# LoRA product of the last stage as three products of rounded and remainder halves, and one buffer for the inverse sums

## The edit

`b_lora` is loaded into `f_sb`, and split once into `b_lora_hi` (ScalarE, tile 0) and `b_lora_lo` (GpSimd, tile 0). `hw_t` becomes one rounded buffer, written by ScalarE, and one remainder buffer, written by VectorE between the dense evacuation and the attention norms of the next tile. TensorE does nine LoRA products where there were three, with the transpose of `hw` twelve products ahead of the end of the base product and no longer eight. The inverse sums have one buffer, and a load of it waits for the divide of the tile before.

```diff
--- before.py
+++ after.py
@@ -726,9 +726,10 @@
         sem = lambda name: ctx.enter_context(nc.semaphore(name))
         self.o_in, self.inv_dram = o_in, inv_dram
         self.o = [sb(f"ctx_t{i}", [P, KC, P]) for i in range(2)]
-        self.inv = [sb(f"inv{i}", [P, KC, P]) for i in range(2)]
+        self.inv = sb("inv", [P, KC, P])
+        self.b_lora_lo = ctx.enter_context(nc.sbuf_tensor("b_lora_lo", [P, HID], F32R))
         self.o_loaded = [sem(f"o_loaded{i}") for i in range(2)]
-        self.inv_loaded = [sem(f"inv_loaded{i}") for i in range(2)]
+        self.inv_loaded = sem("inv_loaded")
         self.sums = sb("sums_sb", [P, TG])
         self.sums_in, self.inverted, self.inverse_kept = sem("sums_in"), sem("inverted"), sem("inverse_kept")
 
@@ -754,10 +755,12 @@
         cols = slice(t * P, (t + 1) * P)
         sp.dma_start(self.o[i][:], self.o_in[bass.ds(n * GROUPS, GROUPS), :, cols].rearrange("g p s -> p g s")
                      ).then_inc(self.o_loaded[i], 16)
+        if n * TPG + t > 0:
+            sp.wait_ge(self.divided, n * TPG + t)
         for h in range(QPG):
-            sp.dma_start(self.inv[i][h * HD:(h + 1) * HD],
+            sp.dma_start(self.inv[h * HD:(h + 1) * HD],
                          self.inv_dram[bass.ds(n * GROUPS, GROUPS), h, cols].partition_broadcast(HD)
-                         ).then_inc(self.inv_loaded[i], 16)
+                         ).then_inc(self.inv_loaded, 16)
 
 
     def divide(self, dve, n, t):
@@ -765,8 +768,8 @@
         n, t = n + t // TPG, t % TPG
         i = t % 2
         dve.wait_ge(self.o_loaded[i], (n * 2 + t // 2 + 1) * 16)
-        dve.wait_ge(self.inv_loaded[i], (n * 2 + t // 2 + 1) * 64)
-        dve.tensor_tensor(self.o[i][:], self.o[i][:], self.inv[i][:], ALU.mult).then_inc(self.divided, 1)
+        dve.wait_ge(self.inv_loaded, (n * TPG + t + 1) * 64)
+        dve.tensor_tensor(self.o[i][:], self.o[i][:], self.inv[:], ALU.mult).then_inc(self.divided, 1)
 
     def high(self, act, n, t):
         n, i = n + t // TPG, t % 2
@@ -1386,7 +1389,7 @@
         two = lambda name, shape: [sb(f"{name}{i}", shape) for i in range(2)]
 
         idn = context.ident
-        bd, bb, b_lora = sb("bd", [P, HID]), sb("bb", [P, HID]), sb("b_lora", [P, HID])
+        bd, bb, b_lora = sb("bd", [P, HID]), sb("bb", [P, HID]), (sb("b_lora_hi", [P, HID], F32R), context.b_lora_lo)
         rev = sb("rev", [P, EXPERTS])
         minus_half = sb("minus_half_f", [P, 1])
         wa = [sb(f"wa_{k}", [P, KC, WA], F32R) for k in ("hi", "lo")]
@@ -1405,7 +1408,8 @@
         logits, top, first, second = (two(f"{k}_", [P, EXPERTS]) for k in ("logits", "top", "first", "second"))
         score, best = two("score", [P, EXPERTS]), two("best", [P, 1])
         gap, expo, half, w1, w2 = (two(f"{k}_", [P, 1]) for k in ("gap", "expo", "half", "w1", "w2"))
-        comb, hw, hw_t = two("comb", [P, EXPERTS]), two("hw", [P, ER]), two("hw_t", [P, P])
+        comb, hw = two("comb", [P, EXPERTS]), two("hw", [P, ER])
+        hw_t = [sb(f"hw_t_{k}", [P, P], F32R) for k in ("hi", "lo")]
         ps_f = ps("ps_f", HID)
         ps_x = [ps(f"ps_x{i}") for i in range(2)]
         ps_ra, ps_h = ps("ps_ra"), ps("ps_h")
@@ -1434,6 +1438,10 @@
         hw_done = sem("hw_done")
         hwt_turned = sem("hwt_turned")
         hwt_done = sem("hwt_done")
+        hwt_lo_done = sem("hwt_lo_done")
+        b_in = sem("b_in")
+        b_hi_done = sem("b_hi_done")
+        b_lo_done = sem("b_lo_done")
         ffn_done = sem("ffn_done")
         f_done = sem("f_done")
         z_done = sem("z_done")
@@ -1476,7 +1484,7 @@
             load_x(0, 1)
             load_wa(1)
             load_wa(2)
-            sp.dma_start(b_lora[:], b_lora_in).then_inc(consts_in, 16)
+            sp.dma_start(f_sb[:], b_lora_in).then_inc(b_in, 16)
             sp.dma_start(bb[:], b_base.partition_broadcast(P)).then_inc(consts_in, 16)
 
             sp.wait_ge(context.inverted, 2)
@@ -1515,6 +1523,10 @@
             def body(n, t, rest):
                 if rest >= 2:
                     context.low(pool, n, t + 2)
+                if n * TPG + t == 0:
+                    pool.wait_ge(b_hi_done, 1)
+                    pool.tensor_tensor(b_lora[1][:], f_sb[:], b_lora[0][:].bitcast(F32), ALU.subtract
+                                       ).then_inc(b_lo_done, 1)
                 if rest >= 1:
                     root(0, n, t + 1)
                     root(1, n, t + 1)
@@ -1526,7 +1538,7 @@
 
         @block.scalar
         def _(act):
-            act.sem_inc(hwt_done, CREDIT)
+            act.sem_inc(ffn_done, CREDIT)
 
             def affine(k, buf, n, t, done):
 
@@ -1547,10 +1559,14 @@
                                    ).then_inc(x2_hi_done, 1)
                 if rest >= 2:
                     context.high(act, n, t + 2)
+                if n * TPG + t == 0:
+                    act.wait_ge(b_in, 16)
+                    act.activation(b_lora[0][:], f_sb[:], ACT.Copy).then_inc(b_hi_done, 1)
                 act.wait_ge(gap_done, n * TPG + t + 1)
                 act.activation(expo[i][:], gap[i][:], ACT.Exp).then_inc(expo_done, 1)
                 act.wait_ge(hwt_turned, n * TPG + t + 1)
-                act.activation(hw_t[i][:], ps_h[:, 0:P], ACT.Copy).then_inc(hwt_done, 1)
+                act.wait_ge(ffn_done, n * TPG + t + CREDIT)
+                act.activation(hw_t[0][:], ps_h[:, 0:P], ACT.Copy).then_inc(hwt_done, 1)
                 if rest >= 1:
                     affine(0, a_sb, n, t + 1, y_done)
                 affine(2, f_sb, n, t, z_done)
@@ -1644,9 +1660,9 @@
 
             def ffn_norm(n, t):
                 i, tile = t % 2, n * TPG + t
-                dve.wait_ge(ffn_done, tile + 1)
+                dve.wait_ge(ffn_done, tile + 1 + CREDIT)
                 if tile == 0:
-                    dve.wait_ge(consts_in, 32)
+                    dve.wait_ge(consts_in, 16)
                 dve.wait_ge(out_stored, tile * 16 + CREDIT)
                 dve.tensor_tensor(f_sb[:, 0:HEAD_COLS].rearrange("p (b n) -> p b n", b=2),
                                   ps_f[:].rearrange("p (b n) -> p b n", b=2)[:, :, 0:HALF_COLS],
@@ -1680,6 +1696,9 @@
                 router(n, t)
                 if rest >= 1:
                     evacuate_dense(n, t + 1)
+                dve.wait_ge(hwt_done, n * TPG + t + 1)
+                dve.tensor_tensor(hw_t[1][:], ps_h[:, 0:P], hw_t[0][:].bitcast(F32), ALU.subtract
+                                  ).then_inc(hwt_lo_done, 1)
                 if rest >= 1:
                     attention_norms(n, t + 1, n)
                 ffn_norm(n, t)
@@ -1690,7 +1709,7 @@
         @block.tensor
         def _(pe):
 
-            LATE, LATE_HW = 16, 8
+            LATE, LATE_HW = 16, 12
             ALL = 3 * KC
             x2_parts = (x2_hi, x2_lo)
 
@@ -1718,16 +1737,21 @@
                 pe.wait_ge(wa_loaded[2], 32)
                 products(pe, ps_f[:, 512:512 + HALF_COLS], x2_parts, wa, WA_BLOCKS[2], 0, ALL - LATE_HW, False)
                 pe.wait_ge(hw_done, tile + 1)
+                if tile > 0:
+                    pe.wait_ge(hwt_lo_done, tile)
                 pe.transpose(ps_h[:, 0:P], hw[i][:], idn[:]).then_inc(hwt_turned, 1)
                 products(pe, ps_f[:, 512:512 + HALF_COLS], x2_parts, wa, WA_BLOCKS[2], ALL - LATE_HW, ALL, False)
-                pe.wait_ge(hwt_done, tile + 1 + CREDIT)
+                pe.wait_ge(hwt_done, tile + 1)
                 if tile == 0:
-                    pe.wait_ge(consts_in, 32)
-                for bank, first, width in ((ps_f[:, 0:HALF_COLS], 0, HALF_COLS),
-                                           (ps_f[:, 512:512 + HALF_COLS], HALF_COLS, HALF_COLS),
-                                           (ps_ra[:, RA:RA_COLS], HEAD_COLS, HID - HEAD_COLS)):
-                    mm = pe.matmul(bank, hw_t[i][:], b_lora[:, first:first + width], start=False,
-                                   stop=True, skip_group_check=(first == HEAD_COLS))
+                    pe.wait_ge(b_lo_done, 1)
+                for h_part, b_part in ((0, 0), (0, 1), (1, 0)):
+                    if h_part == 1:
+                        pe.wait_ge(hwt_lo_done, tile + 1)
+                    for bank, first, width in ((ps_f[:, 0:HALF_COLS], 0, HALF_COLS),
+                                               (ps_f[:, 512:512 + HALF_COLS], HALF_COLS, HALF_COLS),
+                                               (ps_ra[:, RA:RA_COLS], HEAD_COLS, HID - HEAD_COLS)):
+                        mm = pe.matmul(bank, hw_t[h_part][:], b_lora[b_part][:, first:first + width], start=False,
+                                       stop=(h_part == 1), skip_group_check=(first == HEAD_COLS))
                 mm.then_inc(ffn_done, 1)
 
             loop_tiles(pe, body)
```

## What the kernel has to compute

```python
x = x + _layernorm(attention(_layernorm(x)))          # 32 heads, 8 key groups, block-sparse causal mask
x = x + _layernorm(ffn(_layernorm(x)))

def ffn(xf):                                          # xf: 4096 x 1024
    base = xf @ W_base.T + b_base
    logits = xf @ W_router.T
    rw, sel = jax.lax.top_k(logits, 2)
    rw = jax.nn.softmax(rw, axis=-1)
    w = jnp.einsum('tk,tke->te', rw, one_hot(sel))
    h = jnp.einsum('td,erd->ter', xf, A)
    lora = jnp.einsum('ter,te,eor->to', h, w, B) * SCALING
    return base + lora
```

## Baseline

| | |
|---|---|
| time, median of 3 | 3155.32 us (3153.68 to 3155.43) |
| the profiled execution's own time | 3155.3 us |
| its span | 3153.5 us |
| mean granted clock of TensorE | 0.987 |
| PE busy | 3056.8 us (97%) |
| DVE busy | 2022.7 us (64%) |
| ACT busy | 1329.7 us (42%) |
| POOL busy | 1700.7 us (54%) |
| stretch 2500 to 3050 us: PE, DVE, ACT, POOL busy | 550.0, 317.9, 104.9, 134.4 us |

### One profiled run, no edit

One profiled execution on the slowest core, in us unless ns is written; L12 is line 12 of the kernel. 1 busy time (PEld: TensorE's weight loads), 2 busy tenths in 40 slices (PEclk: granted clock), 3 DMA queues, 4 the chain that ended last, 5 costly groups with the idle time before them and its releaser, 6 DMA issues. The chain is left out here.

```text
span 3153.5 us, 50817 instructions
## 1 busy us (share of the span) xinstructions
PE 3056.8 (97%) x18656; PEld 2161.3 (69%) x18656; DVE 2022.7 (64%) x4894; ACT 1329.7 (42%) x2535; POOL 1700.7 (54%) x1043
## 2 busy tenths in 40 slices
PE   6999999899999999999999999999789999999997
PEld 5888888655555555555555555555479999999996
DVE  7766775576666766666666666666155555555554
ACT  3222222256666666666666666666411111111111
POOL 2222222268878888888878888888612222222221
PEclk9999999899999999999999999999899999999998
DMA  5333333313212232123222232121252222222221
GB/s 181 124 114 122 122 130 108 110 36 84 66 46 70 69 80 64 38 70 83 59 64 58 70 83 59 40 71 52 70 201 79 80 80 80 80 80 80 80 79 37
DMA packets 214040, 259.92 MB, mean 82 GB/s; under 512 B 48160, under 2 KB 131616, under 8 KB 213792
## 3 DMA queue, kind: packets, MB, share of 16 engines
q1 hardware_dynamic: 213792, 256.68, 28.3%
HBM read 165.85 MB, written 90.24 MB: 81 GB/s over the span
## 5 line engine op out<-in xcount | busy, mean ns | idle before, releaser
L1214 ACT ACTIVATE probs<-ps_s 128x512 f32<-128x512 f32 (+2 forms) x1856 | 945.1, 577 | 500.8 <-PE ps_s L1280 474.6
L1154 POOL TENSOR_TENSOR total<-total,probs 128x2048 f32<-128x2048 f32 (+6 forms) x288 | 810.5, 2814 | 27.0 <-POOL total L1154 2.8
L1280 PE MATMUL ps_s<-qp,kp 97*128 97x512 f32 (+3 forms) x2368 | 757.1, 364 | 7.2 <-ACT probs L1214 3.2
L1280 PEld LDWEIGHTS ps_s<-qp,kp 97*128 97x128 f32 x2368 | 425.5, 190 | 283.4 <-ACT probs L1214 146.9
L233 DVE CUSTOM_DVE_ANT_0 masked<-ps_d,mask_diag 128x512 bf16<-128x512 f32 (+3 forms) x667 | 421.9, 638 | 171.9 <-PE ps_d L142 171.1
L1300 PE MATMUL ps_o<-probs,v_a 128*32 128x512 f32 (+7 forms) x4736 | 473.1, 491 | 11.9 <-POOL probs L1127 5.9
L142 PE MATMUL ps_d<-kp,qp 96*128 96x512 f32 (+3 forms) x1178 | 461.5, 395 | 1.8
L237 DVE TENSOR_REDUCE part_max<-ps_d 128x1 f32<-128x512 f32 (+2 forms) x511 | 318.6, 624 | 155.3 <-PE ps_d L142 152.9
L1508 POOL TENSOR_TENSOR rstd<-var_eps,minus_half_f 128x1 f32<-128x1 f32 x96 | 52.9, 551 | 551.4 <-DVE var_eps L1580 551.4
L493 POOL TENSOR_TENSOR swapped<-swapped,cos_sin 128x512 f32<-128x512 f32 x80 | 126.1, 1576 | 360.4 <-DVE swapped L597 360.4
L1140 POOL TENSOR_TENSOR total<-probs 128x1536 f32<-128x1536 f32 (+1 forms) x64 | 275.4, 4303 | 22.6 <-ACT probs L1214 13.5
(11 more groups left out here) (144 smaller groups left out, 5223.5 us busy)
## 6 DMA issues: line engine op xcount, KB each, us to landing
qp<-q_hi SPq DMA_DIRECT2D x128, 256.0 KB, 3.9
xin<-x_dram SPq DMA_DIRECT2D x32, 512.0 KB, 4.0
q_hi<-hi SPq DMA_DIRECT2D x64, 256.0 KB, 2.0
q_lo<-lo SPq DMA_DIRECT2D x64, 256.0 KB, 2.3
qp<-q_lo SPq DMA_DIRECT2D x64, 256.0 KB, 4.6
o_all<-o_sb SPq DMA_DIRECT2D x64, 256.0 KB, 2.5
ctx_t<-o_all SPq DMA_DIRECT2D x32, 512.0 KB, 6.4
inv<-inv_sums SPq DMA_DIRECT2D x128, 128.0 KB, 5.9
```

Source lines behind the costliest of these rows:

```text
L1154: pool.tensor_tensor(into, into, probs[gs % 4][:, :, at:at + end - start], ALU.add).then_inc(added, 1)
L1214: act.activation(probs[gs % 4][:, h, cols], ps_s[tile % 3][:, cols], ACT.Exp).then_inc(exp_done, 1)
L1280: mm = pe.matmul(ps_s[tile % 3][:, at:at + end - start], kp[w // UPB % 2][0:3 * HD + 1, key * P:(key + 1) * P], qp[w % 4][0:3 * HD + 1, h, ...
```

## On the chip

The kernel now needs 0.81% more time.

| | before | after |
|---|---|---|
| time, median of 4 | 3155.38 us (3153.68 to 3156.02) | 3181.81 us (3181.0 to 3183.79) |
| ratio to before | | 1.0081 (95% interval 1.0062 to 1.0100) |
| span of the profiled execution | 3153.5 us | 3179.4 us |
| mean granted clock of TensorE | 0.987 | 0.988 |
| PE busy in 550 us of the last stage (2500 to 3050) | 550.0 us | 533.4 us |

The change made the kernel 26.4 us slower. The LoRA product itself became shorter, and TensorE, which had no idle time in the steady part before, now has some in every tile. Nothing differs ahead of the last stage: it begins at 2277.3 us in the one trace and 2277.7 us in the other.

What follows compares the result with a forecast made beforehand. TensorE paced the last stage; after the change it was to wait for x_lo behind VectorE's delayed norms. 14 us (thirty periods) + 4 (start) - 0.3 = about 18 us, 3173 us; forecast 3172 us, range 3160 to 3184.

Steps and rivals of the forecast that it cites:

- Direction and mechanism: Last stage: slower (chance 0.84), as VectorE's wait moves the norms 1.9 us later and TensorE waits some 0.7 us for x_lo.
- LoRA product: TensorE, each tile: nine one-pass products take 1.47 us instead of 1.72, saving about 0.25 us, 8 us over 32 tiles.
- Period: Steady tiles of the last stage: from 26.36 to about 26.8 us, 0.47 us more, 14 us over thirty periods.
- a slack of 1.44 us: Before the router product: x_lo ended at 2782.58, 1.44 us ahead of the product needing it at 2784.02.
- the delay of the norms: VectorE, each tile: norms start at about 2768.95 and no longer at 2767.08, 1.9 us later.
- Start of the stage: First tile: ScalarE rounds the LoRA weights before the exponential, so the first transpose comes an estimated 3 to 4 us late.
- the term of -0.3: In the sum 14 + 4 - 0.3: 0.3 us taken off, with no explanation given in the prediction.
- Single inverse buffer: Inverse sums in the last stage: the buffer is refilled some 20 us before its next use and costs nothing.
- The other side: Norms delayed under 1.2 us: x_lo stays ahead, 8 us saved, start gives back 3, 3150 us; chance of faster 0.07.

## Review

### Why the time was inside the range, and what was mis-sized

**The main cause.** VectorE works through its list in order, and the change put into that list, ahead of the attention norms, a subtraction that needs the transposed `hw` from TensorE. VectorE stands idle for 1.66 us at that place in every tile. Everything behind it is late by that much and by the subtraction, 1.84 us together, up to `x_lo`, which TensorE's router product needs. The slack there was 1.28 us, so TensorE now waits, 0.78 us in each tile. So the last stage, which TensorE alone had paced with 26.36 us per tile, is paced by a loop through TensorE, ScalarE, VectorE and GpSimd with 27.07 us. That is shown by moving nothing but the moment of the transpose, in every tile but the first: ten products (of 0.177 us) earlier, with all of the added work kept, the period was 26.06 us and the kernel took 3152.5 us; four products later, the period was 27.77 us and the kernel took 3203.9 us. The Trainium skill, page "TensorE: Matmul & The Clock Gate", section "Architectural detail: the array is 16× 32×32, not 1× 128×128", says that the queues of ScalarE and VectorE are strictly first in, first out; the trace agrees, as the norms had their input at 2755.8 and started at 2757.7, behind the subtraction.

**Direction and mechanism: right.** The prediction said slower, by a wait of VectorE that moves the norms about 1.9 us and reaches TensorE through `x_lo`. The expected time was 3172 us in a range of 3160 to 3184; 3181.8 was measured, near its upper edge, so the size was too small: about 17 us expected, 26.4 measured.

**LoRA product: close.** It was to save 0.25 us per tile on TensorE. It saves 0.31: 1.41 us in place of 1.72. The 248 columns take 0.12 us and not 0.14.

**Period: the term that was mis-sized.** The step "the period becomes about 26.8 us, 0.47 us more, or 14 us over thirty periods" should have said 27.07 us, 0.71 us more, 21 us. The larger part of the miss is a reading. The prediction took the moment at which TensorE needs `x_lo` from the chain of waits, 2784.02, and so a slack of 1.44 us. In that chain a train of products without a wait begins where the product before it ends, but the products overlap. The timeline of the kernel before has the first router product itself at

```profile
2783.86 0.33 PE L806 MATMUL ps_ra<-wa_hi,x_hi 128*128 128x384 f32 x1
```

`x_lo` ended at 2782.58, so the slack was 1.28 us, 0.16 us less. Next, the 24 products were priced as a train that never waits, 4.20 us from the start of the first to the start of the product behind the last. Behind a wait it is 4.31 us (2746.19 to 2750.50 in the kernel after), 0.11 us more in each round of the loop. Third, the hand-over from `x_lo` to the product, 0.04 us, was left out. That makes 0.31 us; the delay of the norms, 1.84 us and not 1.87, and the prediction's rounding up take a few hundredths off it, which leaves the 0.24 us. (In the chains of waits the first two parts appear as one: 4.47 to 4.48 us for the 24 products behind a wait, 4.20 us without one, and 4.20 us again in the kernel with the early transpose.)

**Start of the stage: the size near by luck, the mechanism named in part.** The estimate was 3 to 4 us, by the rounding of the LoRA weights ahead of the first exponential, and it is 4.46 us. With the rounding put behind the exponential, 4.3 of 4.7 us, counted from the landing of the base weights, came back, so nearly all of it hangs on that rounding. But of TensorE's 3.26 us of idle time 1.76 us are a stall that the prediction did not have: one VectorE step of the router took 1.92 us in place of 0.16 while GpSimd made the remainder of the weights. A further 1.5 us came behind the idle time, as the twelve products took 3.67 us at a granted clock of 0.57, where twelve at 0.177 us take 2.1 us. The rounding's own delay is what is left of the idle time, 1.5 us.

**The sum.** It was 14 us for the periods and 4 us for the start, less 0.3 us, about 18 us. Measured are 21.4 us behind the second tile's router product and 4.46 us ahead of it. No run shows what the term of -0.3 stands for. The sum gives 3173 us, and the forecast was 3172.

**Single inverse buffer: right.** Alone on the kernel before it gave 3156.6 us, ratio 1.0001 (0.9992 to 1.0010), with the period unchanged. In the changed kernel the refill is issued at 2776.54 and the divide that uses it starts at 2797.11, 20.6 us later, as the prediction had it.

**The other side.** The prediction's strongest way to a faster kernel was a remainder that delays the norms by less than 1.2 us, with 3150 us. The change itself delays them by 1.84 us, but with the transpose ten products earlier the delay is 0.08 us, and the kernel took 3152.5 us: against 3155.6 us for the kernel before, ratio 0.9993 (0.9984 to 1.0003), no difference that this measurement can tell from none. The gain of 0.3 us per tile is there in the period: from the second tile's router product to the end that trace is 9.4 us shorter than the one before. The start, 4.1 us longer in it, gives almost half of that back.

### What to carry to other kernels

Before a small step is put into an in-order engine's list, look up when its input is ready, not how long it runs: a 0.29 us subtraction cost 0.71 us per tile because its input came 1.7 us after its turn. Then follow the delay to the next place where the pacing engine waits, and compare it with the slack there (1.28 us in this kernel), read from the start of the waiting instruction itself and not from a piece of the chain of waits. Once a loop through several engines sets the period, the whole delay counts, and moving the producer earlier on the engine that has the room, here ten products of TensorE, costs nothing and takes the loop off the path. It can be moved only as far as its own input allows: in the kernel with the early transpose `hw` was done at 2765.34 and the transpose started at 2765.81, so 0.47 us of room was left.

### What the runs showed of the hardware

- TensorE takes longer for a train of products that begins with a wait: from the first of 24 products of 384 columns to the first product behind them it is 4.31 us after a wait of 0.78 us, and 4.20 us without one, both at a granted clock of 1.00. The whole difference is in the first pair of starts, 0.28 us apart, where the later ones are 0.17 to 0.19 us.
- A step of VectorE on 128 x 1 values with both inputs in SBUF took 1.92 us (2320.40 to 2322.32) while GpSimd's subtraction of 128 x 1024 values ran from 2319.97 to 2322.31; in other tiles it takes 0.16 us. The kernels with the transpose earlier and later, which have the same first tile, show the same 1.92 us. VectorE's subtraction with one input in PSUM, 0.29 us, was not held back by the same GpSimd step in the kernel that rounds the weights later. The Trainium skill, page "SBUF — State Buffer", section "🔬 SBUF: two separate sides", says that VectorE and GpSimd share a pair of ports as an exclusive lock, and that a VectorE step with two SBUF inputs waits for the whole of a GpSimd instruction that reads SBUF and began first; both numbers agree.
- After the 3.26 us wait for the first `hw`, the granted clock was 0.57 over the next 4.0 us, mostly the lower level of 1.2 GHz, and twelve products took 3.67 us where twelve at 0.177 us would take 2.1 us. After the 2.06 us wait ahead of it (to 2317.59), after one of 2.27 us in the kernel that rounds the weights later, and after those of 0.78 us in each later tile, the clock was 1.00.
- A fp32 product of 388 columns took 0.65 us and a fp32r product of the same size 0.177 us, so three of the latter are shorter than one of the former. At 248 columns it is 0.42 and 0.12 us.
